# Attention and feed-forward part run as one interleaved stage, scheduled by places, with the copies of turned attention on ScalarE

## The diff under test

Stages C and D become one stage, `stage_cd`. All engines walk the same numbered places. A sequence of attention starts every 12 places and a pair of hidden chunks (256 tokens, two chunks of 128) every 3 places, from place 31 on; each operation has a fixed offset from its start. The feed-forward part now works on 8 blocks of 256 tokens, 8 pairs each, so gate and up matmuls have 256 columns and are twice as many. The weights are widened once, by GpSimd, and stay in SBUF. SiLU is formed from Tanh on ScalarE and one more operation on VectorE. Exponents and copies of turned attention come in four parts of four heads, and all those copies are on ScalarE. Scores, turned attention and results of the attention share PSUM banks 4 to 7 from the second sequence on; gate, up and projection use banks 0 to 3. The diff is cut to its core.

```diff
+PAIR = 2
+STEP = 3
+PERIOD = 12
+EARLY = 10
+FIRST = 31
+ROWS, CTXS, XROWS = 4, 4, 8
+def stage_cd(nc, g, out_d):
...
+        w_gate, w_up = sb("w_gate", [P, HT, NC, P], F32R), sb("w_up", [P, HT, NC, P], F32R)
+        w_proj = sb("w_proj", [P, HT, D], F32R)
...
+        XT = two("XT", [P, 2, NC, BT], F32R)
+        XT_hi, XT_lo = [t[:, 0] for t in XT], [t[:, 1] for t in XT]
+        work = sb("d_work", [P, 4, PAIR, BT])
+        gate, h = sb("d_gate", [P, PAIR, BT]), [work[:, s] for s in range(2)]
+        h_hi, h_lo = two("d_h_hi", [P, PAIR, BT], F32R), two("d_h_lo", [P, PAIR, BT], F32R)
...
+        gate_bank = g.psum[:, 0, :].rearrange("p (j t) -> p j t", j=PAIR)
+        up_bank = g.psum[:, 1, :].rearrange("p (j t) -> p j t", j=PAIR)
+        proj_bank = [g.psum[:, 2 + t, :] for t in range(2)]
+        chunks = lambda b: g.psum[:, b, :].rearrange("p (c n) -> p c n", c=NC)
+        score_bank = [[chunks(4 * s + r) for r in range(RG)] for s in range(2)]
...
...
+        def lane(b):
+            return (0, 0) if b == 0 else (1, b - 1)
+        def start(b):
+            return EARLY if b == 0 else PERIOD * b
+        def pair_at(place, offset):
+            n = place - FIRST - offset
+            return n // STEP if n % STEP == 0 and 0 <= n < STEP * NB * NP else None
...
+        def sequences_at(place, offset):
+            return [b for b in range(B) if start(b) + offset == place]
+        def widened_at(place):
+            n = place - (FIRST - 13)
+            return (n // STEP, n % STEP) if 0 <= n < STEP * NP else None
...
+                def mask(b, r):
+                    s, n = lane(b)
+                    pool.wait_ge(scores_kept[s], RG * n + r + 1)
+                    pool.affine_select(out=att[s][:, r], in_=att[s][:, r], compare_op=ALU.is_ge, fill=masked_value, base=0,
+                                       pattern=[[0, NC], [-1, P]], channel_multiplier=1).then_inc(masked[s], 1)
+                def widen(q, k):
+                    pair = slice(PAIR * q, PAIR * (q + 1))
+                    pool.wait_ge(w_in[q % 2], 16 * 3 * (q // 2 + 1))
+                    dst, src = ((w_gate[:, pair], gu_bf[q % 2][:, 0]), (w_up[:, pair], gu_bf[q % 2][:, 1]),
+                                (w_proj[:, pair], pr_bf[q % 2][:]))[k]
+                    pool.tensor_copy(dst, src).then_inc(w_wide, 1)
...
+                def exponents(b, r):
+                    s, n = lane(b)
+                    act.wait_ge(max_ready[s], RG * n + r + 1)
                     for c in range(NC):
-                        for r in range(RG):
-                            last = nc.scalar.activation(att[s][:, c, r, :], att[s][:, c, r, :], ACT.Exp,
-                                                        bias=neg_top[s][:, c, r:r + 1], accum_out=total[s][:, c, r:r + 1])
-                    last.then_inc(exp_done, 1)
...
+                        last = nc.scalar.activation(att[s][:, r, c, :], att[s][:, r, c, :], ACT.Exp,
+                                                    bias=neg_top[s][:, r, c:c + 1], accum_out=total[s][:, r, c:c + 1])
+                    last.then_inc(exp_done[s], 1)
+                def keep_turned(b, r):
+                    s, n = lane(b)
+                    act.wait_ge(attT_done[s], RG * n + r + 1)
+                    if RG * n + r >= 2:
+                        act.wait_ge(products_done[s], RG * n + r - 1)
+                    nc.scalar.copy(attT[s][r % 2][:], score_bank[s][1 + r % 2]).then_inc(attT_kept[s], 1)
...
+                def tanh(s):
+                    act.wait_ge(gate_done, s + 1)
+                    if s:
+                        act.wait_ge(h_ready, s)
+                    nc.scalar.activation(gate[:], gate_bank, ACT.Tanh, scale=0.5).then_inc(tanh_done, 1)
+                def split(s):
+                    act.wait_ge(h_ready, s + 1)
+                    if s >= 2:
+                        act.wait_ge(proj_done, s - 1)
+                    nc.scalar.copy(h_hi[s % 2][:], h[s % 2]).then_inc(h_hi_done, 1)
+                def squares_of(s):
+                    if s:
+                        act.wait_ge(summed, s)
+                    nc.scalar.activation(square, h[s % 2], ACT.Square).then_inc(squared, 1)
+                for place in PLACES:
+                    s = pair_at(place, 1)
+                    if s is not None:
+                        tanh(s)
+                    s = pair_at(place, 4)
+                    if s is not None:
+                        split(s)
+                    for b in sequences_at(place, 1):
+                        keep_keys(b)
+                        keep_queries(b)
+                    for b in sequences_at(place, 3):
+                        for r in range(0, 2):
+                            keep_scores(b, r)
+                    for b in sequences_at(place, 4):
+                        for r in range(2, RG):
+                            keep_scores(b, r)
+                    for b in sequences_at(place, 17):
+                        keep_high(b)
+                    for r in range(RG):
+                        for b in sequences_at(place, 8 + r):
+                            keep_turned(b, r)
+                    for r in range(RG):
+                        for b in sequences_at(place, 6 + r):
+                            exponents(b, r)
+                    s = pair_at(place, 5)
+                    if s is not None:
+                        squares_of(s)
...
+                def turn_attention(b, r):
+                    s, n = lane(b)
+                    pe.wait_ge(exp_done[s], RG * n + r + 1)
+                    if r >= 2:
+                        pe.wait_ge(attT_kept[s], RG * n + r - 1)
                     for c in range(NC):
+                        last = nc.tensor.transpose(score_bank[s][1 + r % 2][:, c, :], att[s][:, r, c, :], g.ident[:])
+                    last.then_inc(attT_done[s], 1)
+                def products(b, r):
+                    s, n = lane(b)
+                    pe.wait_ge(attT_kept[s], RG * n + r + 1)
+                    for c in range(NC):
+                        head = c * RG + r
+                        last = nc.tensor.matmul(out_bank[s][:, r, c, :], attT[s][r % 2][:, c, :],
+                                                ctx[b % CTXS][:, head * HD:(head + 1) * HD], start=True, stop=True)
+                    last.then_inc(products_done[s], 1)
...
+                def hidden(s, w, bank, done):
+                    n, p = s // NP, s % NP
+                    for j in range(PAIR):
+                        for c in range(NC):
+                            for k, x in enumerate((XT_lo[n % 2], XT_hi[n % 2])):
+                                last = nc.tensor.matmul(bank[:, j, :], w[:, PAIR * p + j, c, :], x[:, c, :],
+                                                        start=(c == 0 and k == 0), stop=(c == NC - 1 and k == 1))
+                    last.then_inc(done, 1)
+                def gates(s):
+                    n, p = s // NP, s % NP
+                    if s < NP:
+                        pe.wait_ge(w_wide, 3 * (s + 1))
+                    if p == 0:
+                        if n == 0:
+                            pe.wait_ge(XT_done[0], 1)
+                        pe.wait_ge(XT_done[1], 2 * n + 1)
+                    if s:
+                        pe.wait_ge(gate_ready, s)
+                    hidden(s, w_gate, gate_bank, gate_done)
+                def ups(s):
+                    if s:
+                        pe.wait_ge(h_ready, s)
+                    hidden(s, w_up, up_bank, up_done)
+                def project(s):
+                    p = s % NP
+                    pe.wait_ge(h_split, s + 1)
+                    if p == 0 and s:
+                        pe.wait_ge(res_ready, 2 * (s // NP))
+                    for j in range(PAIR):
+                        for t in range(2):
+                            for k, hp in enumerate((h_lo[s % 2], h_hi[s % 2])):
+                                last = nc.tensor.matmul(proj_bank[t], hp[:, j, t * P:(t + 1) * P], w_proj[:, PAIR * p + j, :],
+                                                        start=(p == 0 and j == 0 and k == 0),
+                                                        stop=(p == NP - 1 and j == PAIR - 1 and k == 1), skip_group_check=True)
+                    last.then_inc(proj_done, 1)
+                pe.wait_ge(set_up, 1)
+                for place in PLACES:
+                    s = pair_at(place, 0)
+                    if s is not None:
+                        gates(s)
+                    s = pair_at(place, 1)
+                    if s is not None:
+                        ups(s)
+                    s = pair_at(place, 8)
+                    if s is not None:
+                        project(s)
+                    for b in sequences_at(place, 0):
+                        turn_inputs(b)
+                    for b in sequences_at(place, 16):
+                        turn_out(b)
+                    for b in sequences_at(place, 2):
```

(261 more changed lines are left out.)

388 lines of the change are left out of this document (83 added, 305 removed).

## What the kernel has to compute

```python
x = x + xattn0(layernorm(x), ctx)       # not touched
x = x + moe_ffn(layernorm(x))           # not touched; x is (16, 128, 512)

# the two parts that the change touches
def xattn1(q, k, v):                    # q = layernorm(x), k = v = ctx; 16 heads of 32
    scores = einsum('bhqd,bhkd->bhqk', qh, kh) / sqrt(32)
    scores = where(causal, scores, -10000.0)
    return einsum('bhqk,bhkd->bhqd', softmax(scores), vh)   # heads merged back to 512

def ffn1(x):                            # ternary weights, H = 2048 hidden
    gate, up = split(einsum('bsd,hd->bsh', x, wq_gu), 2)
    h = silu(gate) * up
    h = h * rsqrt(mean(h * h) + eps)
    return einsum('bsh,dh->bsd', h, wq_p)

x = x + xattn1(layernorm(x), ctx, ctx)
x = x + ffn1(layernorm(x))
```

## Where the time went without the edit

| | before |
|---|---|
| device time, median of 3 | 1310.87 us (1309.21 to 1311.9) |
| profiled execution's own time | 1312.94 us |
| its span | 1311.2 us |
| mean granted TensorE clock (share of full speed) | 0.828 |
| PE busy | 1006.6 us (77%) |
| VectorE busy | 714.4 us (54%) |
| ScalarE busy | 533.0 us (41%) |
| GpSimd busy | 379.5 us (29%) |
| stage C's first load issued | 549.1 us |
| first matmul of stage D | 935.3 us |

### Profiler output for the unedited kernel

The page is one execution under the profiler, slowest core; times in us unless marked ns, Lnnn a source line. Parts: engine busy times, 40 slices in busy tenths (PEclk is TensorE's granted clock), DMA queues, the critical chain, the costliest instruction groups (busy, mean ns, idle before and its releaser), DMA issues. The chain is left out here.

```text
span 1311.2 us, 17481 instructions
## 1 busy us (share of the span) xinstructions
PE 1006.6 (77%) x5301; PEld 784.9 (60%) x5301; DVE 714.4 (54%) x1666; ACT 533.0 (41%) x1285; POOL 379.5 (29%) x357
## 2 busy tenths in 40 slices
PE   6878881288898889355665656657799999999997
PEld 3434440276776677145555555647688788788785
DVE  2656653078867877553443533534455555555554
ACT  2433340156655656254444444355133233232232
POOL 1467777546755654221111211211000000000000
PEclk8998995599999999665655556556699999999998
DMA  3483481179988988340010010000300000000000
GB/s 110 98 106 123 122 292 33 26 223 310 302 253 265 314 288 207 93 158 25 24 49 25 25 49 8 1 1 1 148 0 0 32 0 0 32 0 0 33 0 32
DMA packets 86130, 124.91 MB, mean 95 GB/s; under 512 B 22150, under 2 KB 34566, under 8 KB 85664
## 3 DMA queue, kind: packets, MB, share of 16 engines
q1 hardware_dynamic: 67616, 113.76, 27.5%
q0 software_dynamic: 18432, 10.12, 4.0%
HBM read 108.20 MB, written 40.21 MB: 113 GB/s over the span
## 5 line engine op out<-in xcount | busy, mean ns | idle before, releaser
L842 PE MATMUL psum<-xT,w_gu 128*128 128x128 f32 x1216 | 143.7, 278 | 3.9 <-issue 3.8
L842 PEld LDWEIGHTS psum<-xT,w_gu 128*128 128x128 f32 x1216 | 139.7, 193 | 7.4 <-issue 7.3
L277 POOL DMA_INDIRECT slot_token<-token,slots x128 | 125.6, 981 | 51.8 <-issue 34.8
L746 POOL DMA_INDIRECT sums<-y,token_of x64 | 103.3, 1614 | 91.5 <-ACT y L807 50.9
L1188 DVE COPY attT<-psum 128x512 f32<-128x512 f32 x32 | 22.1, 692 | 182.1 <-PE psum L1129 182.1
L1138 PE MATMUL psum<-c_ctx,attT 128*128 128x32 f32 x512 | 108.8, 393 | 10.2 <-DVE att_out L1195 10.2
L1138 PEld LDWEIGHTS psum<-c_ctx,attT 128*128 128x128 f32 x512 | 106.8, 322 | 13.3 <-DVE att_out L1195 13.3
L1000 POOL TENSOR_TENSOR c_rstd<-c_veps,pow_half 128x1 f32<-128x1 f32 x32 | 20.8, 651 | 312.5 <-DVE c_veps L113 312.5
L1297 POOL TENSOR_TENSOR inv<-mean,pow_half 128x4 f32<-128x4 f32 x4 | 4.0, 1012 | 368.6 <-DVE mean L1404 368.6
L1333 PE MATMUL psum<-w_proj,d_h_lo 128*128 128x512 f32 x256 | 101.7, 397 | 7.0 <-issue 6.6
L1324 PE MATMUL psum<-XT_lo,w_gate 128*128 128x512 f32 (+1 forms) x256 | 101.3, 396 | 4.3 <-DVE w_up L1369 2.9
(11 more groups left out here) (156 smaller groups left out, 2089.1 us busy)
## 6 DMA issues: line engine op xcount, KB each, us to landing
w_gu<-in_L_ffn_w_gate_up SPq DMA_DIRECT2D x32, 1024.0 KB, 9.0
w_dn<-in_L_ffn_w_down SPq DMA_DIRECT2D x32, 512.0 KB, 6.3
q_raw<-in_L_ffn_w_gate_up SPq DMA_DIRECT2D x32, 256.0 KB, 5.0
X<-in_x SPq DMA_DIRECT2D x16, 256.0 KB, 3.7
ctx<-in_ctx SPq DMA_DIRECT2D x16, 256.0 KB, 3.9
routed_input<-xr SPq DMA_DIRECT2D x16, 256.0 KB, 2.4
sums<-X SPq DMA_DIRECT2D x16, 256.0 KB
sums<-zero_rows SPq DMA_DIRECT2D x16, 256.0 KB
```

The costliest lines, as they stand in the source:

```text
L277: pool.indirect_dma_start(out=g.slot_token, out_offset=bass.IndirectOffsetOnAxis(ap=slots[j % 2][:, k:k + 1], axis=0), in_=token[j % 2][:] ...
L746: pool.indirect_dma_start(out=g.sums[s], out_offset=bass.IndirectOffsetOnAxis(ap=g.token_of[:, e * NH + n:e * NH + n + 1], axis=0), in_=y[ ...
L842: last = nc.tensor.matmul(bank[:, f, n * P:(n + 1) * P], w_gu[j % 4][:, c, (f0 + f) * P:(f0 + f + 1) * P], xT[j % 2][:, c, n * P:(n + 1) * ...
```

## A guess before measuring

The prediction took TensorE to bound the merged stage: sixteen periods of 33.5 us (536 us), lead-in 45 us, start and tail 13 us, together 594 us instead of 762, so 1143 us. It forecast 1148 us, range 1095 to 1225 us.

## Measured

The kernel now needs 16.8% less time.

The changed kernel takes 1090.12 us (median of 4 runs, 1089.08 to 1091.13) beside 1311.02 us before: ratio 0.8316, 95% interval 0.8302 to 0.8331, 221 us less. The prediction had the direction right but was 58 us too high, outside its range.

What follows compares the result with a forecast made beforehand.

Steps and rivals of the forecast that it cites:

- TensorE as the limit: Merged stage, twelve places (one sequence, four pairs): TensorE work of 8.5 + 4 x 5.5 = 30.5 us.
- Half-width matmuls cost little: Gate and up matmuls, now 256 columns: expected to step in 118 ns, half of a 512-column one.
- Lead-in and tail: Merged stage: 45 us for the lead-in of 26 places with attention alone, 13 us for start and tail.
- I add 3 us for that and for places that end unevenly: Each twelve places: 3 us added, as ScalarE needs about 13 us in the exponents' places where TensorE needs 11.
- the sum, 1143 us: Whole kernel: merged stage 594 us instead of 762, a saving of 168 us from 1311 us.
- The ways to the other side: Merged stage: a low TensorE clock, or places depending on the last; chance of a slower kernel 0.06.
- a clock of 0.6: Merged stage: short attention matmuls and waits hold TensorE's clock, 485 us of work take 808, about 1420 us; called unlikely.
- The likelier rival: Merged stage: dependencies of one place on the last let no engine run ahead, 1180 to 1230 us; no own chance given.

## Afterwards

### Why the prediction was right about TensorE and 58 us too high

**The main cause.** The kernel became 221 us faster because attention and feed-forward part now run at once. With the same instructions but the feed-forward part moved behind the attention, the kernel took 1271.6 us (one run), so the overlap gives 181 us of the 221. TensorE, which in the old attention stage was busy 235 of 381 us at a granted clock of 0.58, is busy 470 of 470 us at 1.00 in the merged stage. Worked out from the busy times of the windows, and not separated by a run, 83 us are filled waits and 102 us come from attention matmuls that run at the full instead of the half clock (together 185). The remaining 41 us are in the attention part itself, which took 342 us instead of 386 also when it ran alone.

**TensorE as the limit: right.** The prediction put a period (one sequence, four pairs) at 8.5 + 4 x 5.5 = 30.5 us, by scaling the old stages' busy time with their granted clock. It measured 30.5 us. That the sum is exact is partly luck: inside it the pair was 5.67 us and the attention 7.8 us, two small errors that cancel. The attention's came from weighting all its busy time with the mean clock of 0.58. In that stage the clock rose just as TensorE ran out of work: from 700 to 720 us it was 0.50, from 720 to 724 us it was 0.93, with TensorE busy 1.52 of 4 us, and from 724 us on it was 0.50 again. Weighted in steps of 2 us, the same 236 us are 130 us at full clock, and not 137. Leaving 58 us of projection matmuls out brought 55 us back (one run), and TensorE had no wait between 604 and 1074 us: it sets the pace from the first feed-forward matmul on.

**Half-width matmuls cost little: right.** 120 ns a step for 256 columns, where 118 were expected; one of 512 columns stepped in 230 ns in the same kernel.

**Lead-in and tail: right.** 45 us, and 13 us for start and tail, were expected; the first pair started 55 us after the stage's begin, and the last matmul was followed by 5 us.

**"I add 3 us for that and for places that end unevenly": wrong, and it is the miss.** All engines walk the same numbered places, twelve to a period. The prediction held that in the four places with exponents ScalarE needs 13 us where TensorE needs 11, and added 3 us to each period. The runs showed nothing in its place: the period was 30.5 us, TensorE's work alone. Sixteen times 3 us are 48 of the 58 us. Another 5 us is the step from the sum, 1143 us, to the forecast of 1148 us, for which the prediction gives no working. The rest is mainly that the last periods have no attention, while the sum charged it in all sixteen: 16 x 30.5 = 488 us, where 480 us passed from the first pair to the last matmul. The term of 3 us failed in two ways.

First, its size. I had added the two durations of an exponent, 388 + 188 ns, to 2.3 us for four. But ScalarE starts the next instruction before the profile's end of the last. The trace of before showed it (timeline of ScalarE, start and duration):

```profile
709.70 0.59 ACT L1033 COPY qT<-psum 128x512 f32<-128x512 f32 x1 [7.15 <-PE psum L1090]
710.18 0.40 ACT L1050 ACTIVATE att<-att,att_neg_max 128x128 f32<-128x128 f32 x1
710.49 0.19 ACT L1050 ACTIVATION_READ_ACCUMULATOR att<-att,att_neg_max 128x1 f32 x1
710.58 0.39 ACT L1050 ACTIVATE att<-att,att_neg_max 128x128 f32<-128x128 f32 x1
...
711.73 0.39 ACT L1050 ACTIVATE att<-att,att_neg_max 128x128 f32<-128x128 f32 x1
```

Four exponents step in 711.73 - 710.18 = 1.55 us, 387 ns each with its accumulator read. In four places that is 3 us less, so about 10 us instead of 13. The six other operations that the sum added at 0.6 us each step in about 0.5 us too (the copy at 709.70 us is followed by the exponent at 710.18). In the trace after, ScalarE's work of these places runs from 815.8 to 826.0 us with 0.9 us idle in it, 9.3 us, and TensorE's takes 9.6 us (816.45 to 826.04). The Trainium skill ("ScalarE: Activation LUTs", section "What ACT_TABLE_LOAD costs") says that ACTIVATEs back to back overlap by about 93 ns. The trace agrees, for the accumulator read too: 388 + 188 - 2 x 93 = 390, beside the 387 measured.

Second, its logic. Even a ScalarE that needs more time than TensorE in some places need not cost anything. With 4.2 us a period of added copies beside the exponents, ScalarE was busy for 13.0 us in those four places (812.98 to 825.95 us), just what the prediction had feared, and the kernel took 1089.7 us, the same. From 604 us on TensorE waited 0.3 us for exponents in all. Places are an order of issue, not a barrier: ScalarE waits for the matmuls of the gate only once in three places, a consumer comes one place or more later, and ahead of the exponents ScalarE has idle time. The limit exists: with 8.4 us added the kernel took 1160 us, TensorE waiting 0.96 and 1.78 us for exponents in a period.

**The ways to the other side did not come.** The prediction thought a clock of 0.6, and a time of 1420 us, unlikely because TensorE would be nearly always busy. It was granted 1.00 from 604 to 1074 us. The run with 8.4 us added shows how near the effect is: 2.7 us of waits cost about 4.6 us a period, since in 10 of 13 periods the 16 matmuls after them took 2.97 to 3.59 instead of 2.15 us. The likelier rival, engines held up by one place's dependence on the last (1180 to 1230 us), did not come either: in those 470 us TensorE did not wait at all.

**The copies on ScalarE: no part in it.** With them on VectorE the kernel took 1087.7 us, within the uncertainty of the 1090.1 us.

Left open: which of the rewritten pieces gave the attention part its 44 us was not tried. Nor was where between 4.2 and 8.4 us the slack of ScalarE ends, nor why the clock stayed at 1.00 in 3 of the 13 periods with waits.

### What to carry to other kernels

When two stages with opposite limits are merged, sum the limiting engine's work at the full clock (busy time times granted clock, taken in short stretches where the clock changes) and begin with that sum: here the waits were filled, and the work that ran at half clock took half the time. It holds only while the other engines leave the limiting one no waits. Take an engine's cost from start to start, never from the sum of durations, and charge another engine's local excess only where it outlasts the distance to its consumer. Once the limiting engine never waits, its own work is what counts: moving 64 copies between two others changed nothing here, and leaving out 58 us of its own work gave 55.

### What the runs showed of the hardware that was not expected

- TensorE busy 71% of 342 us (the rewritten attention alone) was granted 0.50 throughout. In the old attention stage, where it was busy 62%, it was granted 0.58 on average: 0.50 for most of each sequence and 0.93 for about 4 of its 24 us.
- In the run with 8.4 us added to ScalarE, two waits of 0.96 and 1.78 us, 3.3 us from the end of one to the start of the other, stood in an otherwise full stretch. In 10 of 13 periods the next 16 matmuls took 2.97 to 3.59 us instead of 2.15 us, and in three they did not slow.
- An exponent of 128 elements with its accumulator read steps in 387 ns, no more than the ACTIVATE's own duration of 388 ns.
